# Another order of work between the shared MLP and the expert slots of a one-core MoE kernel

### Which function is being tuned?

```python
def moe(x, g, ...):                       # T = 4096 tokens, H = 512, 8 experts, M = 256, top 2
    logits = (x @ wt.T + repeat(g @ wg.T)) / 2
    scores = softmax(logits)
    topk_w, topk_idx = top_k(scores, 2)
    topk_w = topk_w / (topk_w.sum(-1) + 1e-20)
    y_all = (leaky(x @ w_gate[e]) * (x @ w_up[e])) @ w_down[e]      # for every expert e
    y = (y_all[topk_idx] * topk_w).sum(over the two experts)
    p = (leaky(x @ sw_gate) * (x @ sw_up)) @ sw_down                # shared MLP, width 512
    return y + p

def ffn(y, Wg, We, be):                   # 8 experts of 512 x 512, top 2
    topw, sel = top_k(y @ Wg.T, 2)
    cw = softmax(topw) placed at sel
    return sum over e of cw[e] * (y @ We[e].T + be[e])

out = x + ffn(moe(x, cond_64, ...), ...)
```

### What was edited?

SyncE issues the load of slot 2, one of the two late loads of down weights, and the load of slot 3 ahead of the stores of the tiles 14 and 15, and the other late load behind them. ScalarE copies the tiles 12 and 13 ahead of `gu_high(5)`, and the tiles 14 and 15 behind the high part of slot 1 and behind `gu_high(6)`. VectorE makes the low part of slot 1 ahead of `gu_low(3)`. The two 1 MB loads of the shared up and down weights, which stood together behind slot step 3, become 8 loads of 256 KB, one behind each of the slot steps 4 to 11. The small routing product (`route` part 2) stands behind the gate and up products of unit 4 instead of ahead of them.

```diff
@@ -613,13 +613,7 @@
                 if b < 3:
                     sp.wait_ge(s_gu_done, 2 * KC * (b + 1))
                     load_raw(b)
-                for t in range(XB):
-                    if b == KEPT // XB - 1 and t % 2 == 0:
-                        n = 2 + t // 2
-                        sp.wait_ge(gu_lo, splits_before(6 - n) + 1)
-                        sp.dma_start(down_w[:, 2 * n:2 * n + 2, :, :].rearrange("p e k h -> p (e k) h"),
-                                     w_down[2 * n:2 * n + 2].rearrange("e (k p) h -> p (e k) h", p=P)
-                                     ).then_inc(down_late, 16)
+                for t in range(XB if b < KEPT // XB - 1 else 2):
                     store_p(b * XB + t, t % 2)
                 if b == 1:
                     sp.wait_ge(routed[0], 1)
@@ -643,14 +637,32 @@
                 load_slot(s + 5, (u + 5) % 4)
                 cond_step(s, u % 2)
 
-            for s in range(2, 5):
-                load_slot(s, s % 4)
+            def load_down_late(n):
+                sp.wait_ge(gu_lo, splits_before(6 - n) + 1)
+                sp.dma_start(down_w[:, 2 * n:2 * n + 2, :, :].rearrange("p e k h -> p (e k) h"),
+                             w_down[2 * n:2 * n + 2].rearrange("e (k p) h -> p (e k) h", p=P)
+                             ).then_inc(down_late, 16)
+
+            load_slot(2, 2)
+            load_down_late(2)
+            load_slot(3, 3)
+            for j in range(HALF - 2, HALF):
+                store_p(j, j % 2)
+            load_down_late(3)
+            load_slot(4, 0)
             for s in range(4):
                 slot_step(s, s)
+
+            def load_shared_part(n, k):
+                w = (sw_gate, sw_up, sw_down)[n]
+                sp.dma_start(sh_raw[:, n * KC + k, :], w[k * P:(k + 1) * P, :]).then_inc(shared_loaded[n], 16)
+
             sp.wait_ge(gu_lo, GU_ALL)
-            load_shared([1, 2])
+            for k in range(2 * KC):
+                slot_step(4 + k, k % 4)
+                load_shared_part(1 + k // KC, k % KC)
             last = NS - 5
-            run(sp, slot_step, 4, last - last % 4, 4)
+            run(sp, slot_step, 4 + 2 * KC, last - last % 4, 4)
             for s in range(last - last % 4, last):
                 slot_step(s, s % 4)
             load_shared([0])
@@ -1117,7 +1129,6 @@
             for u in range(UNITS):
                 if u == 0:
                     pe.wait_ge(sw_lo, 1)
-                route(0, 2 if u == 4 else -1)
                 b_gate_up(u, 0)
                 chunk = 2 * (u - 1 - HOT_FROM)
                 if 0 <= chunk < 2 * HOTS:
@@ -1128,6 +1139,7 @@
                 b_gate_up(u, 1)
                 if 0 <= chunk < 2 * HOTS:
                     hots(0, chunk + 1, False, chunk + 2 == 2 * HOTS)
+                route(0, 2 if u == 4 else -1)
                 if u == 1:
                     pe.wait_ge(sw_lo, 3)
                 if u:
@@ -1377,7 +1389,7 @@
 
             def split_shared(use, parts=range(3)):
                 for n in parts:
-                    act.wait_ge(shared_loaded[n], 16 * (use + 1))
+                    act.wait_ge(shared_loaded[n], 16 * (1 + use * (KC if n else 1)))
                     copy(sh_w[:, n, 0, :, :], sh_raw[:, n * KC:(n + 1) * KC, :]).then_inc(sw_hi, 1)
 
             act.dma_start(small[:, 0, :], wt).then_inc(small_in, 16)
@@ -1504,13 +1516,14 @@
             gu_high(3)
             act.wait_ge(s_p_done, HALF - XB + 1)
             rows_hi(0, 0, first=True)
+            for j in range(HALF - XB, HALF - 2):
+                b_p_copy(j)
             gu_high(5)
-            for j in range(HALF - XB, HALF - 1):
-                b_p_copy(j)
             act.wait_ge(s_p_done, HALF)
             rows_hi(1, 1, first=True)
-            b_p_copy(HALF - 1)
             gu_high(6)
+            for j in range(HALF - 2, HALF):
+                b_p_copy(j)
             for s in range(4):
                 if s:
                     rows_hi(s + 1, (s + 1) % 2)
@@ -1919,8 +1932,8 @@
             rows_lo(0, 0, 0)
             gu_low(4)
             turn_rows(1, 1)
+            rows_lo(0, 1, 1)
             gu_low(3)
-            rows_lo(0, 1, 1)
             gu_low(5)
             turn_rows(2, 0)
             gu_low(6, counts=GU_AHEAD)
```

### What did one profiled run look like?

How to read it: one execution, slowest core, us unless ns; L and a number is a source line. 1 busy time by engine, 2 the same in 40 slices (tenths; PEclk the granted TensorE clock), 3 DMA queues, 4 the chain that set the end, 5 groups by cost and what they waited for, 6 DMA issues and landing times.

```text
span 1096.0 us, 18373 instructions
## 1 busy us (share of the span) xinstructions
PE 1002.8 (92%) x4720; PEld 772.7 (71%) x4721; DVE 615.8 (56%) x1001; ACT 311.4 (28%) x588; POOL 339.2 (31%) x458
## 2 busy tenths in 40 slices
PE   7999999598999999999989999999899999999900
PEld 6778888365666666666658888887787887888700
DVE  5766653554555555555465555766565644666444
ACT  4412224232333333333342223333311111111100
POOL 0000022423233323000046431122333335767165
PEclk9999999699999999999999999999899999999955
DMA  8711246778878787433469773454654457999797
GB/s 309 254 52 39 77 160 225 256 245 268 252 242 252 235 255 230 141 115 113 134 195 302 234 259 108 138 154 125 219 162 146 150 167 246 321 325 310 262 301 237
DMA packets 144871, 225.10 MB, mean 205 GB/s; under 512 B 15272, under 2 KB 76200, under 8 KB 144696
## 3 DMA queue, kind: packets, MB, share of 16 engines
q1 hardware_dynamic: 114928, 127.44, 34.5%
q0 software_dynamic: 27824, 93.34, 27.9%
q10 hardware_dynamic: 2072, 3.71, 1.0%
HBM read 145.79 MB, written 78.64 MB: 205 GB/s over the span
## 4 chain that ended last, share of the span: by engine, by line
PE 84%; DMA 4%; POOL 4%; DVE 3%; issue 3%; ACT 1%; SPq 0%; ACTq 0%; POOLq 0%; DVEq 0%
PE ps_gu L1064 32%; PE ps_o L1064 22%; PE ps_o L1161 11%; POOL last_z L823 3%; PE ps_gu L979 2%; PE ps_hT L979 2%; PE ps_xT L979 2%; PE ps_o L1112 2%; PE ps_yT L979 2%; PE ps_o L1011 1%; DMA rows<-x_slots 1%; PE ps_r L1201 1%; PE ps_r L1039 1%; PE ps_yT L1201 1%; PE ps_yT L1112 1%
## 5 line engine op out<-in xcount | busy, mean ns | idle before, releaser
L1064 PE MATMUL ps_gu<-gu_w,rows_T 128*128 x852 | 243.8, 436 | 12.3 <-DVE rows_T L1839 8.5
L1064 PE MATMUL ps_o<-ffn_w,rows_T 128*128 x936 | 238.9, 404 | 2.1 <-DVE rows_T L1839 1.7
L1064 PEld LDWEIGHTS ps_gu<-gu_w,rows_T 128*128 128x128 f32 x852 | 165.0, 194 | 80.0 <-issue 46.0
L1064 PEld LDWEIGHTS ps_o<-ffn_w,rows_T 128*128 128x128 f32 x936 | 171.8, 190 | 39.2 <-issue 3.4
L823 POOL DMA_INDIRECT gather_ring<-in_x,idx x71 | 74.1, 1044 | 288.4 <-DMA x_slots<-gather_ring 170.8
L1161 PE MATMUL ps_o<-down_w,hid_T 128*128 x284 | 133.8, 593 | 1.1 <-ACT hid_T L1376 0.6
L1839 DVE TENSOR_TENSOR rows_T<-ps_xT,rows_T 128x512 fp32r<-128x512 f32 x126 | 86.9, 689 | 77.4 <-ACT rows_T L1376 77.1
L1376 ACT ACTIVATE rows_T<-ps_xT 128x512 fp32r<-128x512 f32 x126 | 76.0, 603 | 119.2 <-PE ps_xT L979 104.8
L2024 DVE TENSOR_TENSOR res<-ps_o,bias 128x512 f32<-128x512 f32 x78 | 53.9, 691 | 91.8 <-PE ps_o L1064 77.3
L1064 PE MATMUL ps_gu<-sh_w,rows_T 128*128 128x512 f32 x384 | 98.7, 404 | 1.2 <-ACT rows_T L1376 0.7
L1064 PE MATMUL ps_gu<-x_T,sh_w 128*128 128x512 f32 x384 | 92.8, 396 | 0.0
(11 more groups left out here) (189 smaller groups left out, 1296.0 us busy)
## 6 DMA issues: line engine op xcount, KB each, us to landing
ffn_slots<-res SPq DMA_DIRECT2D x78, 256.0 KB, 2.9
rows<-x_slots SPq DMA_DIRECT2D x284, 64.0 KB
cond_slots<-res SPq DMA_DIRECT2D x71, 256.0 KB, 2.9
x_slots<-gather_ring POOLq DMA_DIRECT2D x35, 512.0 KB, 5.4
we_raw<-in_L_ffn_We SPq DMA_DIRECT2D x32, 256.0 KB, 4.2
x_in<-in_x SPq DMA_DIRECT2D x7, 1024.0 KB, 7.5
gu_raw<-in_L_cond_w_gate SPq DMA_DIRECT2D x8, 512.0 KB, 3.8
gu_raw<-in_L_cond_w_up SPq DMA_DIRECT2D x8, 512.0 KB, 5.3
```

What stands on the lines that cost most here:

```text
L1064: ins = pe.matmul(dst, lhs(l, c), rhs(r, c), start=n == 0, stop=n == len(steps) - 1)
```

### What were the times without the change?

| | us |
|---|---|
| median of 3 runs (lowest, highest) | 1094.99 (1094.51, 1097.07) |
| the profiled execution: its time | 1097.7 |
| the profiled execution: its span | 1096.0 |
| TensorE matmul busy in the span | 1002.8 (92%) |
| share of TensorE in the chain that ended last | 84% |

### Did it help?

Change in run time: -1.5%.

The changed kernel took 1079.71 us (median of 4 runs, 1075.50 to 1081.06), the kernel before 1095.15 us (median of 4, 1094.51 to 1097.07). The ratio is 0.985 with a 95% interval of 0.9819 to 0.988, which is 13 to 20 us off. The profiled execution took 1081.06 us, with a span of 1079.3 us against 1096.0 us.

A forecast was written before the change was run, and what follows sets the result against it. The prediction took TensorE, busy 92% of the span, to bound the kernel. Gains of 4.2, 8.8 and 4.5 us sum to 17.5 us; with 1.5 us left for a late store or load it gave 1079 us, range 1073 to 1087.

The forecast's parts named there:

- Routing product: Ahead of unit 4: TensorE's 2.48 us wait goes and the 24 products behind take 5.61 us, not 7.31; 4.2 us off.
- Passage: From shared MLP to slots: TensorE's waits of 8.5 and 4.4 us shrink as both orders are turned round; 8.8 us off.
- The condition that the forecast set: In the passage: the 8.8 us come off if slot 2 lands before VectorE has done its two splits.
- two idle stretches of VectorE: In the passage: 5.73 us behind ScalarE's tile 14 copy, 3.70 us for slot 2; of 9.4 us about 0.6 stays.
- Shared loads: At the slots: 256 KB pieces keep the rows' lead, ending TensorE's 3.35 us wait and slow products; 4.5 us off.
- What follows the slots: Behind the slots: TensorE bounds the work, and the gather still stays about 20 us ahead of the slot loads.
- 1.5 us were held back: In the passage: an allowance of 1.5 us for a store or load that lands late, giving 1079 us.
- the forecast's sum: The three gains, routing product 4.2, passage 8.8 and shared loads 4.5 us, together 17.5 us.
- The other side: At slots and passage: pieces delay rows, early loads slow stores, lost clock eats all gains; 1099 us, slower 0.03.

### Why was the prediction right, and where it was not?

The main cause of the measured 0.985 (1095.15 to 1079.71 us) is the new order in the passage from the shared MLP to the slots: alone it took 9.3 us off (ratio 0.9915, 0.9894 to 0.9936). The shared weight loads in pieces alone took 6.6 us off (0.994, 0.9918 to 0.9962), and the routing product, which was not timed alone, 4.26 us by the two traces. These add up to 20.2 us against 16.4 for the whole change, which the intervals allow. The forecast was 1079 us, with 1073 to 1087 as the range.

- **Routing product, forecast 4.2 us: 4.26 us.** The wait of 2.48 us went, and the 24 products of the unit took 5.61 us and no longer 7.31, because the granted clock no longer fell to 0.50 behind the wait.
- **Passage, forecast 8.8 us: 8.80 us to the third product of the slots, and 0.55 us more to the fourth,** since that third product ran at a better clock (4.41 us, before 5.18). With the passage's new order alone it took 5.33 us, so the 0.55 us are not the order's own. The condition that the forecast set, that the rows of slot 2 land before VectorE has done two weight splits, held: VectorE transposed them without a wait. The forecast added up two idle stretches of VectorE, 5.73 us behind ScalarE and 3.70 us behind SyncE, and that sum holds only for ScalarE's and SyncE's new orders together: with these two, and VectorE's list as before, the kernel took 8.1 us less. With the new order on ScalarE and VectorE alone the kernel took 3.3 us more than before, as VectorE ran into the missing rows sooner and waited 11.33 us in one piece. With the new order on SyncE alone it took 3.4 us less: the third product came 8.1 us sooner, and then the down weights, issued 2.2 us later than in the changed kernel and 12.2 us in landing (10.1 there), held TensorE for 2.50 us.
- **Shared loads, forecast 4.5 us: 5.12 us** by the traces, from the fourth product of the slots to the eleventh (38.29 us before, 33.17 after). The forecast took the wait of 3.35 us and the 1.2 us of one slow product; all that stood between the same two products came to 0.6 us more. The cause is how much is queued ahead of one slot's rows: before, the rows issued behind 2 MB of weights at 239.16 us were transposed at 251.05. With the two loads four steps apart, 1 MB each, TensorE waited 0.34 us in all. The Trainium skill, DMA: Bandwidth & Descriptors, section on queues, rings and completion order, says that SyncE's copies go through one ring on each DMA engine and that each ring's descriptors are consumed in order. The trace fits this, with 11.9 us from the issue of these rows to their use, where the rows issued behind a 256 KB piece were used 6.7 to 8.6 us behind their issue.
- **What follows the slots was called bound by TensorE, and 1.5 us were held back for a late store or load in the passage.** This step missed. In the changed kernel's passage TensorE waited for no load; the traces give 4.26 + 9.35 + 5.12 = 18.7 us, more than the 17.5 us of the forecast's sum. In the profiled execution 2.88 us of it went back in the second MoE, just behind the change to the second half of its slots, where TensorE waited twice for gathered rows (0.54 and 1.34 us) and one product took 4.61 us for 3.04, at a granted clock of 0.58. The gather that ended the second wait took 7.5 us to land; those at this place in the kernel before took 4.5 to 5.0 us. Of the eight profiles two show a product of 4.61 us there, that of the changed kernel and that of the pieces alone (212.2 us for the stage), and five others take 209.5 to 209.9 us; with the order changed on SyncE and ScalarE it was 210.3. The two with 4.61 us have the loads in pieces, but the code of that stage is the same in all, and each is the profile of the slowest execution of its kernel, which points to chance more than to an effect; no run tells the two apart, and it stays open.
- **That 1079 us came within 1 us of the median is in part luck.** The 1.5 us held back did not go where they were put, and the passage and the shared loads gave 1.2 us more than forecast; a loss that was not forecast took that back in the profiled execution. The four runs spread over 5.6 us, and the interval of the measured ratio, 13 to 20 us, holds both 17.5 and 18.7.
- **The other side, pieces that delay a slot's rows by 2 us each, and early loads that slow the stores,** did not reach TensorE, which had no wait behind any of the eight pieces. VectorE waited for rows behind two of them, 1.65 and 0.43 us, and had the time in hand. ScalarE came to the copy of tile 14 without waiting for a store.

### What carries over to other kernels?

Where several engines, each with its list in order, pass work round in a ring of waits, an idle stretch of one engine is not worth its length by itself: changing the order on one engine can move the wait to the next, and it may grow. Here ScalarE and VectorE alone lost 3.3 us, SyncE alone gained 3.4, SyncE and ScalarE together 8.1, and all three 9.3. Put what the bounding engine needs next ahead of what only has to be done some time, and look at what stands behind it on the same queue: 2 MB of weights that nobody needed soon held up 256 KB that the next step waited for, and spread over eight steps they held up TensorE no more. And a short wait of TensorE can be paid twice, in idle time and in slow products behind it.

### What did the runs show of the hardware?

- A wait of 2.48 us of TensorE, inside a stage at full clock, was followed by products at a granted clock of 0.50, and 24 products took 1.70 us longer; one of 1.34 us in the passage was followed by 12 products in 3.06 us, at full clock. At one place in the second MoE a wait of 1.63 us was followed by full clock in one profile, and a wait of 1.34 us by 0.58 in another, so that the length of the last wait alone did not settle it.
- The 1 MB load of late down weights took 8.0 to 10.1 us from issue to landing in the changed kernel, and the later one 12.2 us with SyncE's order alone, where it left 2.2 us later behind the first slot product, and 12.9 us in the profile with SyncE's and ScalarE's order, where it left no later.
- Executions of one kernel spread over 3 to 13 us here (1090.36 to 1101.9 us in 13 runs of the kernel before), so that a single profile can lie 9 us above the median of its kernel, as that of the order on SyncE and ScalarE did (1096.36 us, median 1087.6).
